# First layer's attention: the context products of two query tiles in one run

### Which function is being tuned?

```python
qkv = jnp.einsum('bsh,hf->bsf', x, wqkv).reshape(b, s, 3, H, D)
q, k, v = (qkv[:, :, 0], qkv[:, :, 1], qkv[:, :, 2])
q = rope_alternate(q, pos)
k = rope_alternate(k, pos)
q = q / jnp.sqrt(jnp.float32(D)).astype(q.dtype)
logits = jnp.einsum('bqhd,bkhd->bhqk', q, k)
probs = jax.nn.softmax(logits + causal, axis=-1)
ctx = jnp.einsum('bhqk,bhkd->bqhd', probs, v).reshape(b, s, H * D)
return jnp.einsum('bsf,fh->bsh', ctx, wo)
```

### Which lines change?

The context products of a narrow tile and of the wide tile behind it are made in one run, in the wide tile's second step (every fourth step), into two column ranges of the same PSUM bank. The tiles of turned probabilities and of inverse sums are four instead of two, the waits go by pairs, and both tiles are scaled one after the other in the step behind.

```diff
@@ -359,12 +359,12 @@
         turned = [s.sbuf(f"turned{i}", [P, 2 * HPG, HD0], F32) for i in range(RING)]
         parts = [s.sbuf(f"parts{i}", [P, 2 * HPG, 2, HD0], F16) for i in range(2)]
         prob = [s.sbuf(f"prob{i}", [P, S], F32) for i in range(2)]
-        probT = [s.sbuf(f"probT{i}", [P, U, S], F32) for i in range(2)]
+        probT = [s.sbuf(f"probT{i}", [P, U, S], F32) for i in range(4)]
         negmax = s.sbuf("negmax", [P, 4], F32)
         total = s.sbuf("total", [P, 4, U], F32)
         inv = s.sbuf("inv", [P, 2, U], F32)
         inv_b = [s.sbuf(f"inv_b{i}", [P, U, HD0], F32) for i in range(2)]
-        inv_row = [s.sbuf(f"inv_row{i}", [P, P], F32) for i in range(2)]
+        inv_row = [s.sbuf(f"inv_row{i}", [P, P], F32) for i in range(4)]
         ctxT = [s.sbuf(f"ctxT{i}", [P, HPG // U, S], F32) for i in range(2)]
         wo_g = s.sbuf("wo_g", [P, B, H * HD0 // P, D], F32)
         sign = s.sbuf("sign", [P, 2 * LAYERS * B * D], F32)
@@ -510,23 +510,21 @@
                 return pe.transpose(probT_ps[q % 2][:, column:column + P], inv_b[p % 2][:].rearrange("p h d -> p (h d)"),
                                     c.identf[:])
 
-            def context(p, slice_no):
-                G, a, i = tiles[p]
-                if slice_no == (i < TPB // 2):
-                    if p >= 1:
-                        pe.wait_ge(ctx_done, p)
-                    done = turn_no["prob", U * p + U - 1, chunks[U * p] - 1] + 1
-                    for e in range(2):
-                        pe.wait_ge(evac[e], (done + 1 - e) // 2)
-                first = 0 if i < TPB // 2 else (i + 1) // U * slice_no
-                if i < TPB // 2 and slice_no == 0:
-                    return
-                for j in range(first, i + 1 if slice_no else (i + 1) // U):
-                    for h in range(U):
-                        last = pe.matmul(ctx_ps[h * HD0:(h + 1) * HD0, 0:P], V[G % 2][:, j, U * a + h, :],
-                                         probT[p % 2][:, h, j * P:(j + 1) * P], start=(j == 0), stop=(j == i))
-                if slice_no == U - 1:
-                    last.then_inc(pv_done, 1)
+            def context(p):
+
+                if p >= 2:
+                    pe.wait_ge(ctx_done, p - 1)
+                done = turn_no["prob", U * p + U - 1, chunks[U * p] - 1] + 1
+                for e in range(2):
+                    pe.wait_ge(evac[e], (done + 1 - e) // 2)
+                for r in (p - 1, p):
+                    G, a, i = tiles[r]
+                    for j in range(i + 1):
+                        for h in range(U):
+                            last = pe.matmul(ctx_ps[h * HD0:(h + 1) * HD0, r % 2 * P:(r % 2 + 1) * P],
+                                             V[G % 2][:, j, U * a + h, :], probT[r % 4][:, h, j * P:(j + 1) * P],
+                                             start=(j == 0), stop=(j == i))
+                last.then_inc(pv_done, 2)
 
             for n in range(TOTAL):
                 if n < ITEMS:
@@ -541,8 +539,9 @@
                     turn_inverse(p).then_inc(t_done, 1)
                 if 0 <= n - TURN < ITEMS:
                     turn(n - TURN)
-                if 0 <= n - CONTEXT < ITEMS:
-                    context(*divmod(n - CONTEXT, U))
+                p = tile_at(n, CONTEXT + U - 1)
+                if p is not None and p % 2:
+                    context(p)
             for half in range(OUTS):
                 k = OUTS * (GROUPS - 1) + half
                 bank["output", k] = (side[:], probT_ps[0][:])[half]
@@ -557,10 +556,10 @@
                 q = turn_no["prob", m, k]
                 if q % 2 == e:
                     eng.wait_ge(t_done, q + 1)
-                    if p >= 2:
-                        eng.wait_ge(pv_done, p - 1)
+                    if p >= 4:
+                        eng.wait_ge(pv_done, p // 2 * 2 - 2)
                     w = min(BANK, width[m] - k * BANK)
-                    last = copy(probT[p % 2][:, h, k * BANK:k * BANK + w], probT_ps[e][:, 0:w])
+                    last = copy(probT[p % 4][:, h, k * BANK:k * BANK + w], probT_ps[e][:, 0:w])
                     if q in rider:
                         last = copy_inverse(eng, copy, rider[q])
                     last.then_inc(evac[e], 1)
@@ -568,9 +567,9 @@
         def copy_inverse(eng, copy, p):
 
             q, column = inv_at[p]
-            if p >= 2:
-                eng.wait_ge(ctx_done, p - 1)
-            return copy(inv_row[p % 2][:], probT_ps[q % 2][:, column:column + P])
+            if p >= 4:
+                eng.wait_ge(ctx_done, p - 3)
+            return copy(inv_row[p % 4][:], probT_ps[q % 2][:, column:column + P])
 
         def take_inverse(eng, copy, n, e):
 
@@ -611,7 +610,7 @@
             def invert(p):
                 dve.wait_ge(exped, (p + 1) * U)
                 if p >= 2:
-                    dve.wait_ge(pv_done, p - 1)
+                    dve.wait_ge(t_done, inv_at[p - 2][0] + 1)
                 dve.reciprocal(inv[:, p % 2, :], total[:, p % 4, :]).then_inc(inv_made, 1)
                 dve.wait_ge(inv_made, p + 1)
                 dve.tensor_copy(inv_b[p % 2][:], inv[:, p % 2, :].unsqueeze(2).broadcast_to([P, U, HD0]))\
@@ -619,11 +618,11 @@
 
             def normalise(p):
                 G, a, i = tiles[p]
-                dve.wait_ge(pv_done, p + 1)
+                dve.wait_ge(pv_done, p // 2 * 2 + 2)
                 q = inv_at[p][0]
                 dve.wait_ge(evac[q % 2], q // 2 + 1)
-                dve.tensor_tensor(ctxT[G % 2][:, a, i * P:(i + 1) * P], ctx_ps[:, 0:P],
-                                  inv_row[p % 2][:], ALU.mult).then_inc(ctx_done, 1)
+                dve.tensor_tensor(ctxT[G % 2][:, a, i * P:(i + 1) * P], ctx_ps[:, p % 2 * P:(p % 2 + 1) * P],
+                                  inv_row[p % 4][:], ALU.mult).then_inc(ctx_done, 1)
 
             def clamp(step):
                 gate = c.gate_b_all[:].rearrange("p l j b d -> p (l j b d)")
@@ -646,8 +645,10 @@
                 if k >= 2:
                     low_part(k - 2)
             for n in range(TOTAL):
-                if tile_at(n, NORMALISE) is not None:
-                    normalise(tile_at(n, NORMALISE))
+                p = tile_at(n, NORMALISE)
+                if p is not None and p % 2:
+                    normalise(p - 1)
+                    normalise(p)
                 if n < ITEMS:
                     row_max(n)
                 take_inverse(dve, dve.tensor_copy, n, 0)
```

### What does the profiler show before the change?

How to read it: one execution, slowest core, us unless ns; L and a number is a source line. 1 busy time by engine, 2 the same in 40 slices (tenths; PEclk the granted TensorE clock), 3 DMA queues, 4 the chain that set the end, 5 groups by cost and what they waited for, 6 DMA issues and landing times. The chain is left out here.

```text
span 1313.5 us, 25798 instructions
## 1 busy us (share of the span) xinstructions
PE 1117.6 (85%) x9455; PEld 741.2 (56%) x9455; DVE 855.2 (65%) x1785; ACT 675.8 (51%) x1493; POOL 342.9 (26%) x362
## 2 busy tenths in 40 slices
PE   5799999999999999999968899577888888531798
PEld 4466666767767676676755787333333332231577
DVE  6787777777777777777762233679888883454243
ACT  3766666666666666665542111245776778500221
POOL 3433222222222222221013100581111111101672
PEclk9899999999999999999987999899999999755899
DMA  4101610000100100000005396112200000040342
GB/s 152 34 17 19 192 25 10 17 17 2 29 6 18 17 18 14 5 22 13 1 1 188 109 282 200 41 33 33 34 2 2 2 2 1 1 120 2 76 76 30
DMA packets 61987, 61.22 MB, mean 47 GB/s; under 512 B 17280, under 2 KB 52016, under 8 KB 61744
## 3 DMA queue, kind: packets, MB, share of 16 engines
q1 hardware_dynamic: 53776, 51.94, 14.7%
q0 software_dynamic: 4352, 5.38, 2.1%
q10 hardware_dynamic: 3744, 2.36, 0.6%
HBM read 40.51 MB, written 13.71 MB: 41 GB/s over the span
## 5 line engine op out<-in xcount | busy, mean ns | idle before, releaser
L608 DVE TENSOR_REDUCE negmax<-score 128x1 f32<-128x128 f32 (+7 forms) x256 | 192.3, 751 | 66.7 <-PE score L486 65.8
L721 ACT ACTIVATE prob<-score,negmax 128x128 f32<-128x128 f32 (+7 forms) x256 | 191.0, 746 | 47.6 <-DVE negmax L608 46.0
L1662 ACT ACTIVATE PT<-st 128x512 f32<-128x512 f32 (+3 forms) x360 | 154.9, 504 | 57.8 <-PE st L1564 55.5
L501 PE MATMUL probT_ps<-identf,prob 128*128 128x128 f32 x1152 | 175.1, 276 | 9.6 <-DVE probT L563 8.7
L526 PE MATMUL ctx_ps<-probT,V 128*64 128x128 f32 x2304 | 168.0, 281 | 1.5 <-DVE ctxT L625 1.5
L501 PEld LDWEIGHTS probT_ps<-identf,prob 128*128 128x128 f32 x1152 | 129.2, 141 | 54.8 <-issue 40.2
L1713 DVE TENSOR_REDUCE parts<-mx 128x2 f32<-128x1024 f32 (+3 forms) x160 | 137.4, 900 | 25.1 <-PE mx L1540 24.0
L563 ACT COPY probT<-probT_ps 128x128 f32<-128x128 f32 (+3 forms) x192 | 86.9, 453 | 124.5 <-PE probT_ps L501 95.0
L563 DVE COPY probT<-probT_ps 128x128 f32<-128x128 f32 (+3 forms) x192 | 112.3, 585 | 55.0 <-PE probT_ps L501 38.5
L526 PEld LDWEIGHTS ctx_ps<-probT,V 128*64 128x64 f32 x2304 | 121.8, 136 | 32.4 <-issue 26.7
L682 POOL TENSOR_TENSOR parts<-turned,parts 128x512 f16<-128x512 f32 x56 | 64.8, 1157 | 259.2 <-ACT parts L702 259.2
(11 more groups left out here) (293 smaller groups left out, 1958.5 us busy)
## 6 DMA issues: line engine op xcount, KB each, us to landing
w_expert<-stacked SPq DMA_DIRECT2D x24, 768.0 KB, 4.6
Qs<-QK SPq DMA_DIRECT2D x16, 256.0 KB, 3.8
stacked<-L_ffn_W SPq DMA_DIRECT2D x2, 2048.0 KB, 13.0
Qs<-QK SPq DMA_DIRECT2D x16, 128.0 KB, 2.5
Qs<-QK SPq DMA_DIRECT2D x32, 64.0 KB, 2.2
stacked<-L_ffn_W SPq DMA_DIRECT2D x8, 256.0 KB, 5.3
w_up<-L_ffn_w SPq DMA_DIRECT2D x8, 256.0 KB, 3.5
w_down<-L_ffn_w SPq DMA_DIRECT2D x8, 256.0 KB, 4.3
```

Of the source, the lines that this page charges most:

```text
L501: last = pe.transpose(probT_ps[q % 2][:, (j % 4) * P:(j % 4 + 1) * P], prob[m % 2][:, j * P:(j + 1) * P], c.identf[:])
L608: dve.tensor_reduce(negmax[:, m % 4:m % 4 + 1], score[m % 2][:, 0:width[m]], AX_X, ALU.max, negate=True).then_inc(maxed, 1)
L721: act.activation(prob[m % 2][:, 0:width[m]], score[m % 2][:, 0:width[m]], ACT.Exp, bias=negmax[:, m % 4:m % 4 + 1], accum_out=total[:, p % ...
L1662: act.activation(PT[e % RINGS][:, r, 0:width], score_bank(n)[:, 0:width], ACT.Exp)\
```

### How long did it take before?

| | |
|---|---|
| Time, median of 3 runs | 1316.72 us (1315.86 to 1317.84) |
| Time of the profiled execution | 1315.32 us |
| Its span | 1313.5 us |
| TensorE (PE) busy | 1117.6 us, 85% |
| VectorE (DVE) busy | 855.2 us, 65% |
| ScalarE (ACT) busy | 675.8 us, 51% |
| Mean granted TensorE clock | 0.941 |
| Context products (L526) | 2304, 168.0 us busy on PE |

### What was predicted before the run?

TensorE was taken to bound the first layer's attention. 128 fewer runs at 0.31 us would save 40 us and 5 to 12 us come back; likeliest 1316.7 - 33 = 1284 us, range 1274 to 1300.

### Faster or slower?

New time over old: 1.0026, so close to no change.

The changed kernel takes 1321.16 us (median of 22 runs, 1318.63 to 1326.85), the kernel before 1317.92 us (22 runs, 1315.33 to 1321.95). The ratio is 1.0026, with a 95% interval of 1.0014 to 1.0038: slower by 0.26%, where 1284 us was forecast.

What follows compares the result with a forecast made beforehand.

Steps and rivals of the forecast that it cites:

- TensorE sets the pace: First layer's attention: TensorE is busy 97.97 of 100 us, VectorE 75.49, ScalarE 63.78, so TensorE's time sets the end.
- a run costs 0.31 us in switching, and 128 fewer give 40 us: TensorE's passages between 128x128 and 128x64 products: 0.31 us per context run; 192 runs become 64, saving 40 us.
- the other changes (four buffers, looser waits, two scalings in a row) move only off-path work: Buffers, waits and scalings around the context runs: they move only off-path work and add no instruction.
- 5 to 12 us come back: Part of the 40 us lost again, as VectorE frees the turning banks later; estimated from 6.8 us of waits, more than doubled.
- VectorE's share: VectorE's busy share in the first layer's attention was to rise from 75 to about 80 per cent.
- The counter-case: Turning-bank waits grow to over 0.6 us per pair; 64 pairs eat the 40 us, about 1320 us; slower given 0.05.

### Why was the prediction wrong?

The forecast was 1284 us (1274 to 1300); 1321.2 us was measured, 0.26% slower (0.14 to 0.38%) than before. A reader needs one picture: of each four steps, 0 and 1 belong to a narrow query tile, 2 and 3 to a wide one. Before, the context products stood in step 1 (narrow) and in steps 2 and 3 (wide, in halves); the change puts all of them into step 3.

**Main cause.** Merging the narrow tile's run into step 3 left TensorE without work in the steps in which VectorE goes through its series of scalings, row maxima, copies, rotation products and the broadcast inverse. TensorE then waited for that inverse 18.1 us in 500 instead of 2.6, and smaller waits grew likewise; in all it sat idle 31.9 us in 500 instead of 11.7. With everything of the change kept and only the narrow run put back in step 1, 64 more runs in all, the kernel took 1301.3 us, 1.2% under the kernel before, that wait was 3.2 us and all idle time of TensorE 12.9 us in 500. Merging the narrow runs thus costs the difference between a ratio of 0.9878 to the kernel before and one of 1.0026, about 20 us net. What it gives back in switching has to be added: 64 x 0.31 = 20 us as reckoned, but only 8 x 1.3 = 10 us if the last group of heads, the one without jobs for VectorE, is the measure. So the merge brings some 30 to 40 us of loss, an estimate. A part of it may not be the place itself: the copy that broadcasts the inverse took 494 ns on average in the changed kernel and 369 ns with the narrow run put back, which can be up to 8.5 of the 18.1 us of waits (an estimate from the copies just ahead of them); no run separates the two.

**That TensorE sets the pace: right for the kernel before, and it did not hold after the change.** It was 97.97 us busy in 100 and fell to 94.18. VectorE did not take over as a rate (75.49 and then 74.52): it is the order in which the two need each other that binds.

**That a run costs 0.31 us in switching, and 128 fewer give 40 us: right in the mechanism, and nearly so in size.** The gaps before context runs and before the scores behind them fell from 46.7 to 12.3 us in 500. With the wide halves alone merged, 64 switches fewer, the kernel took 1301.5 us instead of 1316.8, 15 us of 20. In the last group of heads, in which no jobs are left for VectorE, the full change gave 4.7 of the 5 us of a group. The price isn't the same for every run, though: of the 4.7 us the wide halves gave 3.5 and the narrow runs only the rest, 1.2 to 1.3, where 0.31 us for each had made it 2.5 and 2.5. The Trainium skill says in "TensorEngine Tiling (Array Packing)", section "Key Properties", that changing the tiling mode drains TensorE. By that rule, each passage between 128x128 and 128x64 costs; this case's trace agrees, with 0.17 us of idle weight loading 150 times in 500 us ahead of scores and 125 times ahead of context products.

**That the other changes (four buffers, looser waits, two scalings in a row) move only off-path work: right as far as it was tested.** The kernel with the four buffers, the waits by pairs and the paired scalings, but a run for each tile, came out the same (1301.3 us) as the one with two buffers and the wide halves merged (1301.5 us).

**That 5 to 12 us come back: this is the step that failed.** The term was got by doubling the waits that the profile showed, and those waits were small because the narrow run hid them. In 500 us, the weight loads' idle time shows 34.4 us freed and 31.7 returned, where 5 to 12 us of 40 had been forecast to return, and TensorE's own idle time rose by 20.3 us. The right reckoning could have been read from the trace of the kernel before: at one place a narrow run of 0.88 us stood just ahead of an inverse that TensorE already waited 0.32 us for, so with the run gone most of it was to become a wait. At the same place afterwards the wait was 1.04 us. VectorE's share, forecast to rise from 75 to about 80 per cent, was 74.5: the kernel did not get shorter. How much of VectorE's series lies on the path was shown by moving its 0.49 us of scalings from a place where they ran beside the scores to one inside the series: each pair of tiles took 0.39 us more and the kernel 1343.8 us.

**The counter-case, 1320 us because the narrow context no longer fills the step behind the wide turns: it came true**, in its time and in its place; a slower kernel had been given 0.05. Only the wait was named wrongly: the turning banks cost 8.4 instead of 6.8 us, and the inverse took the rest. The names are of little weight, though: with the inverse made ahead of the copies its wait fell to 2.8 us and that for the banks rose to 21.8, and the kernel took 1309.0 us.

**No place for one lump is good.** With the pair's run moved on by two steps, into step 1, the kernel took 1328.0 us: the inverse was no longer waited for, but the scores waited 13.1 us in 500 for exponentials and a projection 9.4 us for a copy of V. With the run left in step 3 and the jobs for the next group two steps later, it took 1308.5 us, and the kernel before with the same shift 1315.4; VectorE's rotation products then left the series, but the output products began to wait for it at their bank.

What stays open: gain and loss nearly cancel. From the first scores to the last the profiled executions took 620.6 us before and 620.0 us after: 1.1 us less in the first group, 0.9 us more in each of the six in the middle, 4.7 us less in the last. The 3.2 us between the medians are therefore not in that stretch; 2.3 us come once after the last scores, where the long run of the last pair stands alone behind the last inverse. Why the groups come out so nearly even is not explained, and the split of the returned time among inverse, copies and exponentials isn't sharp, as the waits pass into one another.

### What carries over to other kernels?

Between two engines that feed each other in a fixed order, a piece of work is worth its own time and also the wait that it covers. Before moving or merging such a filler, look in the timeline at what stands right behind it and how long the other engine needs to get there from its last release; the small waits of the present profile are not a measure of it. Merge the pieces that hide no wait where they stand (here the halves of the wide tile, 1.2% faster), and leave the one that stands ahead of a late operand.

### What did the runs show of the hardware that was not expected?

The small copy that broadcasts the inverse, on VectorE, took between 0.226 and 1.191 us. In the changed kernel's timeline a slow one runs beside a GpSimd subtraction and ends with it:

```profile
321.28 1.17 POOL L683 TENSOR_TENSOR parts<-turned,parts 128x512 f16<-128x512 f32 x1 [4.04 <-ACT parts L703]
321.33 1.19 DVE L616 COPY inv_b<-inv 128x128 f32<-128x128 f32 x1
```

Its mean was 444 ns before and 494 ns after in the stretch from 100 to 600 us, and 369 ns with the narrow run put back in its step. That these differences come from the two engines being shifted against each other is a guess from the one place above. The Trainium skill, in "SBUF — State Buffer", section "Who interferes with whom", says that some VectorE copies and GpSimd need the same pair of ports and that the later one is blocked until the first is done. The instance above, 0.05 us later at its start and over 0.07 us after the subtraction, agrees; whether this copy is one of those no run shows, and none tried that pair apart.
